# ScalarE's mixing products moved behind the eviction of the keys, the bias columns' eviction moved forward, the masked bias ahead of the fourth scatter

**Profiler page.** The page is one execution under the profiler, slowest core; times in us unless marked ns, Lnnn a source line. Parts: engine busy times, 40 slices in busy tenths (PEclk is TensorE's granted clock), DMA queues, the critical chain, the costliest instruction groups (busy, mean ns, idle before and its releaser), DMA issues.

```text
span 567.9 us, 15530 instructions
## 1 busy us (share of the span) xinstructions
PE 490.5 (86%) x4183; PEld 377.0 (66%) x4184; DVE 388.3 (68%) x1384; ACT 364.8 (64%) x793; POOL 362.5 (64%) x606
## 2 busy tenths in 40 slices
PE   2779999977788988889988799886988999999992
PEld 1679999953355555455555455544578999999992
DVE  5868898723467878789777886879866555555540
ACT  1679999976577666877666765675456455445550
POOL 6748878824323478777777766776477775555652
PEclk9999999997699999999999998999989999999997
DMA  9446666600000000000000000000366422222220
GB/s 320 143 125 182 167 182 195 203 1 1 1 1 2 2 11 16 17 21 20 17 15 11 20 19 10 14 20 18 93 179 178 122 77 76 63 66 69 69 62 6
DMA packets 32636, 39.91 MB, mean 70 GB/s; under 512 B 5296, under 2 KB 19250, under 8 KB 32578
## 3 DMA queue, kind: packets, MB, share of 16 engines
q1 hardware_dynamic: 27648, 30.43, 19.2%
q0 software_dynamic: 4256, 8.53, 4.4%
q10 hardware_dynamic: 674, 0.27, 0.2%
HBM read 29.88 MB, written 9.66 MB: 70 GB/s over the span
## 4 chain that ended last, share of the span: by engine, by line
PE 59%; DVE 13%; issue 9%; ACT 8%; POOL 6%; DMA 1%; SPq 0%; POOLq 0%; ACTq 0%; DVEq 0%
PE bank L797 11%; PE bank L809 11%; PE bank L842 8%; PE bank L722 5%; POOL rs L416 4%; PE bank L914 3%; PE bank L901 3%; ACT xs L676 3%; PE bank L824 3%; PE bank L735 3%; PE bank L870 3%; DVE mx L1263 3%; PE bank L859 3%; PE bank L915 3%; DVE xs L1234 2%
## 5 line engine op out<-in xcount | busy, mean ns | idle before, releaser
L842 PE MATMUL bank<-xs,qt 128*64 128x512 f32 x256 | 73.0, 649 | 33.8 <-ACT xs L676 32.1
L1263 DVE TENSOR_REDUCE mx<-bank 128x8 f32<-128x512 f32 x64 | 44.0, 688 | 59.0 <-PE bank L845 58.3
L534 POOL DMA_INDIRECT out<-eo_b,er_b x53 | 56.6, 1068 | 41.9 <-DVE eo_b L1205 24.7
L436 POOL DMA_INDIRECT rows<-row,pos x64 | 65.5, 1024 | 24.4 <-issue 23.7
L636 ACT ACTIVATE pt<-bank 128x512 f32<-128x512 f32 x64 | 37.9, 593 | 63.0 <-PE bank L870 62.8
L809 PE MATMUL bank<-w_sb,xs 128*128 x552 | 73.2, 276 | 0.9 <-DVE xn_area L1205 0.9
L722 PE MATMUL bank<-tok_area 128*128 128x128 f32 x512 | 70.0, 280 | 0.0
L809 PEld LDWEIGHTS bank<-w_sb,xs 128*128 128x128 f32 x552 | 67.2, 192 | 1.4 <-issue 1.2
L722 PEld LDWEIGHTS bank<-tok_area 128*128 128x128 f32 x512 | 64.8, 195 | 1.4
L623 ACT ACTIVATE xs<-bank 128x512 f32<-128x512 f32 x69 | 41.2, 597 | 36.7 <-PE bank L797 36.6
L1010 DVE BATCH_NORM_STATS2 st<-xs 128x6 f32<-128x128 f32 x256 | 55.0, 277 | 13.3 <-POOL nm L418 8.4
(11 more groups left out here) (192 smaller groups left out, 1082.2 us busy)
## 6 DMA issues: line engine op xcount, KB each, us to landing
xs<-in_x SPq DMA_DIRECT2D x64, 256.0 KB, 2.8
tok_out<-in_w SPq DMA_DIRECT2D x16, 256.0 KB, 2.9
er_b<-rows SPq DMA_DIRECT2D x53, 66.0 KB
w_sb<-in_w SPq DMA_DIRECT2D x12, 256.0 KB, 5.2
tok_area<-rows SPq DMA_DIRECT2D x16, 66.0 KB, 2.5
rows<-row,pos POOLq DMA_INDIRECT x64, 2.6
out<-eo_b,er_b POOLq DMA_INDIRECT x53
rows<-pad SPq DMA_DIRECT2D x12, 66.0 KB
```

The lines of the kernel that those rows point to most:

```text
L436: nc.gpsimd.indirect_dma_start(out=rows[:, :], out_offset=bass.IndirectOffsetOnAxis(ap=pos[:, k, t:t + 1], axis=0), in_=row[:, k, t, 0:ROW ...
L534: nc.gpsimd.indirect_dma_start(out=out, out_offset=bass.IndirectOffsetOnAxis(ap=r[:, TOKEN:TOKEN + 1].bitcast(I32), axis=0), in_=o, in_off ...
L842: mm(sc[s * SEQ:(s + 1) * SEQ, :], qt[:, k, c:c + SEQ], kmix[:, k, :, c:c + SEQ], start=True, stop=False, skip_group_check=True)
L1263: v_.tensor_reduce(mx[:, t % 2, :], sc, X, ALU.max).then_inc(b_mx, 1)
```

**Starting point.**

| | before |
|---|---|
| time, median of 3 runs | 579.52 us (572.31 to 581.05) |
| profiled execution, its own time | 569.78 us |
| its span | 567.9 us |
| mean granted TensorE clock | 0.966 of full speed |
| busy TensorE | 490.5 us, 86% |
| busy VectorE | 388.3 us, 68% |
| busy ScalarE | 364.8 us, 64% |
| busy GpSimd | 362.5 us, 64% |

**Task.**

```python
h = tok(x)                      # layernorm of x [128,256,128], 4 rows joined, @ W + b, gelu -> [128,64,128]
h = h + attn(layernorm(h))
h = h + ffn(layernorm(h))       # top-1 of 6 experts, capacity 64 per sequence, 128 -> 512 -> 128

def attn(x):                    # 8 heads that share q and k, mixed per head by a vector
    q = x @ Wq.T;  k = x @ Wk.T
    v = (x @ Wv.T).reshape(b, l, h, dh).transpose(0, 2, 1, 3)
    scores = einsum('bld,hd,bsd->bhls', q, mixing, k)
    cb = einsum('bsd,hd->bhs', x, Wb)
    probs = softmax((scores + cb[:, :, None, :]) / sqrt(d / h))
    ctx = einsum('bhls,bhsd->bhld', probs, v)
    return ctx.transpose(0, 2, 1, 3).reshape(b, l, d) @ Wd.T + bd
```

**Change tried.** On ScalarE the products of heads 4, 5 and 6 move from behind the values' eviction (head 4) and from behind the exponentials of the third quarter (heads 5 and 6) to the head of the second quarter, right behind the eviction of the keys. The eviction into `cbt` moves ahead of the third quarter's exponential. Head 7 moves from the fourth quarter to the end of the third. On GpSimd the product that makes `cbm` moves between the third and the fourth scatter; before, it stood behind both. On TensorE the wait for `cbm` moves behind the first two matmuls of the group's first scores, to the ones that read `cbm`. No instruction is added and none removed.

```diff
@@ GpSimd, body2
                 if behind:
-                    scatter(u - S6, (par - S6) % 4, (2, 3))
+                    scatter(u - S6, (par - S6) % 4, (2,))
                 if runs(S1):
                     ...
                         head_bf[:, :].unsqueeze(1).unsqueeze(3).to_broadcast([CB, 2, H, SEQ]), ALU.mult
                         ).then_inc(b_cbm, 1)
+                if behind:
+                    scatter(u - S6, (par - S6) % 4, (3,))
@@ ScalarE, body2
                 for t in range(T):
 
+                    if t == 1 and runs(S1):
+                        act.wait_ge(b_kt, g1 + 1)
+                        for h in (4, 5, 6):
+                            nc.scalar.activation(kmix[:, k1, h, :], kt[:, k1, :], ACT.Copy, scale=mix_sb[:, h:h + 1])
                     s, tt = (S2, t - 2) if t > 1 else (S3, t + 2)
...
                     if t == 2 and runs(0):
                         norm(u, par % 2, (2, 3))
+                    if t == 2 and runs(S1):
+                        need(act, b_cbtr, g1 + 1)
+                        need(act, b_cbm, g1)
+                        nc.scalar.activation(cbt[:, :], bank[2][0:CB, 0:P // 2].bitcast(BF16), ACT.Copy).then_inc(b_cbt, 1)
...
                         ins.then_inc(b_va, 1)
-                        act.wait_ge(b_kt, g1 + 1)
...
                     if t == 2 and runs(S1):
-                        need(act, b_cbtr, g1 + 1)
-                        need(act, b_cbm, g1)
-                        nc.scalar.activation(cbt[:, :], bank[2][0:CB, 0:P // 2].bitcast(BF16), ACT.Copy).then_inc(b_cbt, 1)
-                    if t > 0 and runs(S1):
-                        for h in ((4,), (5, 6), (7,))[t - 1]:
-                            ins = nc.scalar.activation(kmix[:, k1, h, :], kt[:, k1, :], ACT.Copy, scale=mix_sb[:, h:h + 1])
-                        if t == 3:
-                            ins.then_inc(b_kma, 1)
+                        nc.scalar.activation(kmix[:, k1, 7, :], kt[:, k1, :], ACT.Copy, scale=mix_sb[:, 7:8]).then_inc(b_kma, 1)
@@ TensorE, body2
                             need(pe, b_kma, g + 1)
-                            need(pe, b_cbm, g + 1)
                         need(pe, b_sub, n - 1)
                         ...  # the two matmuls of qt and kmix
+                        if t == 0:
+                            need(pe, b_cbm, g + 1)
                         ...  # the two matmuls of of_bf and cbm
```

**Forecast.** GpSimd's own order of work was to become the loop's limit. Savings of 10, 1.5 and 3 us gave 14, taken as 12, from a base of 578 to 566 us, 2.3% under the median; range 559 to 574 us.

**Effect.** The kernel now needs 5.5% less time.

| | before | after |
|---|---|---|
| time, median | 575.91 us (571.77 to 581.05, 4 runs) | 542.13 us (541.22 to 542.88, 4 runs) |
| ratio, 95% interval | | 0.9449 [0.9368, 0.9531] |
| profiled execution, its span | 567.9 us | 541.1 us |
| first masked bias to last masked bias (`cbm`), start to start | 129.15 to 390.61: 261.5 us | 129.12 to 360.22: 231.1 us |
| busy TensorE | 490.5 us, 86% | 484.9 us, 90% |

The change is faster by 5.5%, far more than the 2.3% that was forecast. One remark on the times: over all runs the kernel before takes either 570.6 to 572.3 us or 579.5 to 585.6 us, and the ratio is taken over fast runs alone; its profiled execution took 569.78 us. The gain in the two profiles is 26.8 us.

The account below looks back on a forecast made before the run.

Parts of the forecast that it names:

- five early groups: Attention groups fed by bodies without scatters, where GpSimd has slack: the whole 2.0 us wait saved in each, 10 us.
- two written-out bodies with scatters: Attention bodies written out ahead of the loop: about 0.8 us saved in each, 1.5 us in all.
- the later ones: Nine or so later attention bodies, limited by GpSimd's own order of work: 0.35 us saved in each, 3 us.
- TensorE's wait for the last mixing product: Ahead of each group's first scores: the 2.00 us wait goes, as ScalarE's last product ends over 2 us earlier.
- third to fifth bodies, The first two bodies: Counted among the five groups at 2.0 us each, the whole of TensorE's wait saved.
- The step that failed first: TensorE's wait at the first scores, priced by its length alone: 2.00 us in a loop body, 29.3 us over 14 groups.
- The second step that failed: GpSimd in the loop hardly waits, 0.34 and 0.27 us a body, so only about 0.35 of 2.00 us come through.
- The strongest way to the other side: ScalarE waits for late transposed columns, exponentials and context slip; a microsecond more in each of 11 bodies leaves 579 us.
- losses of another kind: The step from one limit to the other loses some of the saved time: 12 us taken instead of 14.

**Why the gain was 5.5% and not 2.3%.**

The main cause of the measured outcome is the new place of three mixing products on ScalarE. They now fill the time in which ScalarE waited behind the eviction of the keys, and TensorE's stop of about 2 us, at most 3.8, ahead of each group's first scores (29.3 us over 14 groups) is gone, and with it most of the work at the lower clock that followed some of these stops. With that part of the change alone the kernel took 550.1 us, against 571 to 586 us before and 542.1 us with the whole change. The rest of the change without it gave nothing (585.2 us).

The forecast added up three terms for the saved time: 10 us for five early groups, 1.5 us for two written-out bodies with scatters, 3 us for the later ones. From the start of one masked bias to the next, the bodies saved 15.7, 3.8 and 10.9 us. Point by point:

- The forecast said that TensorE's wait for the last mixing product goes, since three products of 0.7 us fit into 2.66 us of idle time. That was right. The profile after has no such wait.
- It said that the third to fifth bodies would save 2.0 us each. They saved 1.81, 1.93 and 1.97 us.
- The step that failed first: the wait was priced as its own length. In the kernel before, TensorE's stop was at times followed by work at half the clock. Its second body ran at 0.77 of the full clock and kept TensorE busy for 18.25 us, its twelfth and thirteenth at 0.90 and 0.91, for 16.44 and 16.61 us; the same bodies of the kernel after, at the full clock, took 13.90, 15.02 and 15.12 us of work. From these differences the lower clock cost some 4.4, 1.4 and 1.5 us, about 7 us in the profiled execution; this is an estimate. The page before showed it in its line of the granted clock (a 7 and a 6 in tenths near 128 to 156 us, and not a 9), and the forecast did not read it. The test was the kernel before with 2.7 us of useless matmuls put into TensorE's stop in each group but the first. In its profile the same three bodies were granted 1.00 and took 15.8, 17.4 and 17.7 us instead of 20.0, 18.5 and 18.7, and the kernel took 567.6 us, within 1.5 us over its runs, where the kernel before took 570.6 us at least, 582.0 in the median, with a spread of 15 us. More such stretches in other executions would also explain why the medians differ by 33.8 us and the profiles by 26.8. The mean granted clock of seven executions of the kernel before lies between 0.936 and 0.960, and the longer ones have the lower clock; but they have no trace here, so this stays an inference.
- The second step that failed: GpSimd was rightly named as the limit of the loop, and TensorE does now wait for its bias parts, but its slack was mis-sized. The forecast let 0.35 us a body through, out of 0.34 and 0.27 us of idle time ahead of the bias parts and of the masked bias, and gave no reason for the halving. Another body of the same loop had 0.65 and 0.28 us. Measured were 0.7 to 0.9 us in the bodies at the full clock (17.14 to 16.25 us), so about all of this idle time was freed. The loop does go at GpSimd's pace: with 1.0 us less of GpSimd's work a body, two loop bodies took 15.1 and 15.5 us and the kernel 533.7 us.
- The two written-out bodies with scatters were put at 0.8 us each and saved 2.0 and 1.8. Before the change GpSimd idled in them 1.9 and 2.1 us outside its scatters, so the small slack of the loop did not hold there.

GpSimd's row before and after bears this out. From start to start, three stretches of its body each fell by 0.32 us. From the second scatter to the bias parts it was 1.29 us (278.62 to 279.91), and it is 0.97 us (275.41 to 276.38): the 0.34 us of idle time is gone. From the third scatter to the row statistics (L501, now L503) it was 4.54 us (282.00 to 286.54), and it is 4.22 us (262.36 to 266.58): this holds the 0.27 us. From the token statistics (L452) to the first scatter it was 3.01 us (274.19 to 277.20), and it is 2.69 us (271.31 to 274.00). This third stretch the forecast did not count; the difference is idle time ahead of L455, 0.46 us in the body shown, and the next body before the change (291.32 to 294.02, 2.70 us) lacks it already.

```profile
274.19 0.20 POOL L452 TENSOR_SCALAR sm<-st 128x4 f32<-128x4 f32 x1
...
275.12 1.02 POOL L455 TENSOR_TENSOR rs<-sm,cst 128x4 f32<-128x4 f32 x1 [0.46 <-POOL sm L453]
...
277.20 1.11 POOL L436 DMA_INDIRECT rows<-row,pos  x1 [0.56 <-issue]
...
282.00 1.03 POOL L436 DMA_INDIRECT rows<-row,pos  x1 [0.57 <-issue]
...
286.54 0.19 POOL L501 TENSOR_SCALAR sm<-st 128x4 f32<-128x4 f32 x1
...
297.05 0.21 POOL L469 CAST cb<-cbf 128x32 bf16<-128x32 f32 x1 [0.65 <-ACT cbf L660]
```

```profile
271.31 0.20 POOL L452 TENSOR_SCALAR sm<-st 128x4 f32<-128x4 f32 x1
...
271.92 1.02 POOL L455 TENSOR_TENSOR rs<-sm,cst 128x4 f32<-128x4 f32 x1
...
274.00 1.11 POOL L436 DMA_INDIRECT rows<-row,pos  x1 [0.55 <-issue]
```

The Trainium skill, page "Perfetto Trace Analysis", section "GPSIMD Engine Instruction", advises to time this engine's instructions from start to start and not by the durations shown. The rows agree with it: L478 shows 0.23 us before and 0.41 us after, yet from its start to the scatter behind it are 0.79 and 0.75 us.

- The first two bodies had been put at 2.0 us each and saved 3.0 and 7.1 us. In the first, the first scores start 1.3 us earlier (129.91 instead of 131.19), as they no longer wait for the masked bias, and TensorE is back at its full clock by 135 us instead of 137. In the second the stop was 2.84 us and the lower clock lay behind it.
- The strongest way to the other side, that ScalarE's wait for the transposed columns would hold up the exponentials, did not show: ScalarE waits for them 2.6 us in seven groups, 0.4 us at most, and none of the 15 bodies is longer than before.
- The part on the bias path was not priced by itself. With only the mixing order changed, TensorE waited for the masked bias instead (16.0 us over 16 groups), and with the bias path changed too the time fell by another 8.0 us, from 550.1 to 542.1. Which of its three moves does that was not tried.
- 3.3 us of the gain are given back at the end of the attention stage, where the forecast had held back 2 us for losses of another kind. TensorE stops there several times for VectorE's part of the last groups' softmax and context, 2.07 us at most. From 376 to 393 us it was granted 0.61 of its clock, and in the matching stretch before, from 403.4 to 420.4 us, 0.90.

**What to carry to other kernels.**

Price a stop of TensorE that recurs in every pass of a loop by its length and by the clock behind it: compare the same matmuls behind different stops, and read the granted clock stretch by stretch before summing. Where a kernel's runs spread by 2% and more, ask whether such stops are the reason, and test it by keeping TensorE busy in them. When an engine of low busy share is about to become the limit, add up its waits over whole bodies, and over more than one of them, before saying how much of a gain it lets through; check them by times from start to start.

**What the runs showed of the hardware that was not expected.**

- The same stop of 2.0 us was followed by scores of 1.08 us in most loop bodies of the kernel before and by scores of 1.97 or 1.98 us in five of nine bodies in a row of the kernel with only the bias path changed; all nine were granted 0.91.
- Useless work made a kernel faster: with 2.74 us of extra matmuls in each of 15 groups it took 567.6 us, against 570.6 us in the shortest run and 582.0 us in the median without them.
- A scatter on GpSimd is followed sooner by arithmetic than by another scatter: 1.06 us from its start to the masked bias's (262.36 to 263.42), 1.34 and 1.41 us to the next scatter's (before, 282.00 to 283.34; after, 274.00 to 275.41).
